# A two-layer transformer kernel: another order of sums and quantisations in its prologue, conversions moved within chunk 0, and some waits reordered

## The edit

Staging gets a sixth float32 buffer, laid over the first halves of the four ring buffers (in four pieces). All 16 units are summed first (W1, W2, with W2's units 0 and 1 summed as the first of their matrix), and then all 16 are quantised; `total` for both matrices runs between. Two units of the matrix that is quantised first, and all 8 of the other, are loaded again: 26 loads. `LOADS` and `PREP` name the matrices by index: 1 is W2, 0 is W1. The two ternary units are converted to `wb` by transfers ahead of the quantised stores, and VectorE subtracts 1 from them in the ring as before. Of the conversions within f1 of chunk 0 two of four remain, one is dropped behind the q projection, and others are put at the k/v/r stage and the chunk's end. In all chunks some waits and steps stand in another order.

```diff
-    ring = [sb(f"ring{i}", [128, U], BF16) for i in range(RING)]
+    rings = sb("ring", [128, RING * U], BF16)
+    ring = [rings[:, i * U:(i + 1) * U] for i in range(RING)]
...
-    more = {36: 1}
+    more = {36: 1, 73: -1}
...
-        return 4 <= k < FIRST and (KVR <= loads[k] < FV or k in (TN_AT, TN_AT + 1))
+        return 4 <= k < FIRST and KVR <= loads[k] < FV
...
-    def stage_of(ld):
-        return {19: 0, 20: 1, 21: 2}.get(ld, ld % 5)
+    LOADS = ([(1, n) for n in range(8)] + [(0, n) for n in range(8)] + [(0, 0), (0, 1)] + [(1, n) for n in range(8)])
+    STAGES = [0, 1, 2, 3, 4, 5, 0, 1, 2, 3, 5, 4, 0, 1, 2, 3, 5, 4, 0, 1, 2, 3, 4, 0, 1, 2]
+    PREP = ([(1, 0, n, n) for n in range(8)] + [(0, 0, n, 8 + n) for n in range(8)]
+            + [(0, 1, n, 8 + n if n > 1 else 16 + n) for n in (2, 3, 4, 5, 6, 7, 0, 1)]
+            + [(1, 1, n, 18 + n) for n in range(8)])
...
-    P_AT = {51: (0, 0), 58: (0, 1)}
-    TOT_AT = {15: 0, 48: 1}
+    P_AT = {42: (0, 0), 52: (0, 1)}
+    TOT_AT = {33: (0, 2), 34: (1, 2)}
...
+            held = 2 if c < LAST else 3
             for un in range(8):
...
-                    take_bank(("wo", c, 1))
-                    wo(0, range(7))
-                    wo(1, range(7))
+                    for early in range(held):
+                        take_bank(("wo", c, early))
+                        wo(early, range(7))
...
             mix(p, xk, CMK)
+            mix(p, xv, CMV)
             if p and c < LAST:
                 tern_evac(c, 0, 3)
-            mix(p, xv, CMV)
...
-            if u == 41:
-                xq2(c, 1, 0)
-                xq2(c, 1, 1)
+            if u in (41, 43):
+                xq2(c, 1, u // 43)
...
-        for k in range(5, 24):
+        for k in range(5, 16):
             prep(k)
+        total(0)
+        total(1)
         z_sum(0, 0)
         normed(0, 0, 0)
-        s_evac(0)
-        for k in range(24, 32):
+        for k in range(16, 32):
             prep(k)
...
                 oc, m = q // 3, q % 3
+                if q == 3:
+                    after(c, 39)
                 if m == 0 and oc:
                     den(c, oc - 1)
...
-            src = wt[k - TN_AT] if k in (TN_AT, TN_AT + 1) else wc[loads[k]]
-            e.dma_start(out=ring[k % RING][:], in_=src).then_inc(s_wp[k % RING], 16)
+            e.dma_start(out=ring[k % RING][:], in_=wc[loads[k]]).then_inc(s_wp[k % RING], 16)
...
-        for o in range(16):
+        for i in range(2):
+            e.dma_start(out=wb[TN + i], in_=wt[i]).then_inc(s_tc[i], 16)
+        for o, j in enumerate(QUANTS):
             e.wait_ge(s_pq, o + 1)
...
-                if c == 0 and un in (3, 10, 17, 24) or c == 1 and un in (5, 15, 25):
+                if c == 0 and un in (7, 20) or c == 1 and un in (5, 15, 25):
                     cast(1)
...
                 cast_at(("u", 0, 0, 3))
-                cast_at(("q", 1, 1))
                 cast_at(("q", 1, 5))
...
-                wload(30)
-                wload(31)
                 wload(32)
...
-                if c == 1 and oc in (1, 4, 7):
+                if c == 0 and oc in (2, 4) or c == 1 and oc in (1, 4, 7):
                     cast(1)
...
+            if c == 0:
+                cast(1)
             for p in range(2):
                 store(c, p)
```

More of the change, by code:

```diff
@@ L97, in build_nc @@
     hs2 = sb("hs2", [128, 8], F32)
-    wsum = sb("wsum", [128, 20], F32)
+    wsum = sb("wsum", [128, 24], F32)
     wcol = sb("wcol", [128, 8], F32)
@@ L123, in build_nc @@
     vv = V[:].rearrange("q (r j d) -> q r j d", r=2, j=16)
-    stage = [x1[:], hqT[0].bitcast(F32), hqT[1].bitcast(F32), xA[1][:], H[:, 16384:24576].bitcast(F32)]
+    quarters = rings[:].bitcast(F32).rearrange("q (r h c) -> q r h c", r=4, h=2)[:, :, 0, :]
+    stage = [x1[:], hqT[0].bitcast(F32), hqT[1].bitcast(F32), xA[1][:], H[:, 16384:24576].bitcast(F32), quarters]
     pbuf = tmp[:, 0:2048].bitcast(BF16)
@@ L144, in build_nc @@
     s_cast = [sem(f"s_cast{u}") for u in range(W1)]
-    s_ld = [sem(f"s_ld{i}") for i in range(5)]
+    s_ld = [sem(f"s_ld{i}") for i in range(6)]
+    s_tc = [sem("s_tc0"), sem("s_tc1")]
     s_stg, s_tn, s_ts = sem("s_stg"), sem("s_tn"), [sem("s_ts0"), sem("s_ts1")]
@@ L195, in exps @@
         return (E0, G % 4 * 1024) if cc == 0 else (E, G % 2 * 1024)
-    def stage_of(ld):
-        return {19: 0, 20: 1, 21: 2}.get(ld, ld % 5)
+    LOADS = ([(1, n) for n in range(8)] + [(0, n) for n in range(8)] + [(0, 0), (0, 1)] + [(1, n) for n in range(8)])
[3 more added lines that the diff above has]
+            + [(1, 1, n, 18 + n) for n in range(8)])
+    PREPS, QUANTS = len(PREP), [8 * m + n for m, ps, n, ld in PREP if ps]
     def stage_turn(ld):
-        return sum(stage_of(n) == stage_of(ld) for n in range(ld + 1))
+        return sum(n == STAGES[ld] for n in STAGES[:ld + 1])
     def last_read(ld):
-        m, i = ld // 11, ld % 11
-        return 16 * m + (i if i < 3 else 5 + i) + 1
+        return max(k for k, p in enumerate(PREP) if p[3] == ld) + 1
     XN_AT = {(0, 3): 0, (1, 0): 1, (1, 1): 2, (1, 2): 3}
@@ L507, in tensor_prog @@
             if s in TOT_AT:
-                m = TOT_AT[s]
+                m, sums = TOT_AT[s]
                 ps = take_bank(("tot", m))
-                e.wait_ge(s_ws, m + 1)
-                done["tot", m] = mark(e.matmul(ps[:, 0:1], bass.AP(cst, 8, [[16, 128], [0, 128]]), wsum[:, 16 + m:17 + m], start=True, stop=True))
+                e.wait_ge(s_ws, sums)
+                done["tot", m] = mark(e.matmul(ps[:, 0:1], bass.AP(cst, 8, [[16, 128], [0, 128]]), wsum[:, 22 + m:23 + m], start=True, stop=True))
         for c in range(NCH):
@@ L653, in wo @@
                 return ins
+            held = 2 if c < LAST else 3
             for un in range(8):
                 hf = (un // 2) % 2
-                if un != 1:
-                    take_bank(("wo", c, un))
                 if un == 0:
                     e.wait_ge(s_rw, 8 * c + 7)
-                    take_bank(("wo", c, 1))
-                    wo(0, range(7))
-                    wo(1, range(7))
+                    for early in range(held):
+                        take_bank(("wo", c, early))
+                        wo(early, range(7))
                     e.wait_ge(s_rw, 8 * (c + 1))
-                done["wo", c, un] = mark(wo(un, range(7 if un < 2 else 0, 8)))
+                elif un >= held:
+                    take_bank(("wo", c, un))
+                done["wo", c, un] = mark(wo(un, range(7 if un < held else 0, 8)))
                 if un in (5, 7):
@@ L727, in wl_load @@
         def wl_load(k):
-            st_ = stage_of(k)
+            st_, (m, n) = STAGES[k], LOADS[k]
             if stage_turn(k) > 1:
-                e.wait_ge(s_stg, max(last_read(n) for n in range(k) if stage_of(n) == st_))
-            e.dma_start(out=stage[st_], in_=wl[8 * (k // 11) + (k % 11) % 8]).then_inc(s_ld[st_], 16)
+                e.wait_ge(s_stg, max(last_read(i) for i in range(k) if STAGES[i] == st_))
+            elif st_ == 5:
+                e.wait_ge(s_mm, done["q", 0, 7])
+            src = wl[8 * m + n]
+            if st_ == 5:
+                src = src.rearrange("q (r c) -> q r c", r=4)
+            e.dma_start(out=stage[st_], in_=src).then_inc(s_ld[st_], 16)
         e.wait_ge(s_wq[0], 16)
-        for k in range(19):
+        for k in range(len(LOADS)):
             wl_load(k)
         for k, unit in enumerate(loads):
-            if k == 6:
-                for n in range(19, 22):
-                    wl_load(n)
             if k < 2 or by_pool(k):
@@ L750, in sync_prog @@
             if W1 <= unit < TN and k < FIRST:
-                j = unit - W1
-                o = j // 8 * 8 + (j - 3) % 8
+                o = QUANTS.index(unit - W1)
                 e.wait_ge(s_pst[o % 4], 16 * (o // 4 + 1))
             if unit >= TN and k < FIRST:
-                e.wait_ge(s_ts[unit - TN], 16)
+                e.wait_ge((s_tc if k in (TN_AT, TN_AT + 1) else s_ts)[unit - TN], 16)
             if W1 <= unit < TN:
@@ L897, in scalar_prog @@
             else:
-                e.wait_ge(s_stg, max(last_read(n) for n in range(22) if stage_of(n) in (1, 2)))
+                e.wait_ge(s_stg, max(last_read(n) for n in range(len(LOADS)) if STAGES[n] in (1, 2)))
             for un in range(32):
@@ L1442, in after @@
                 step(c + 1, s)
-        def prep(k):
[L1446 to L1484, removed]
@@ new lines, in total @@
+        def total(m):
+            t_wait(("tot", m))
+            ps_, read = place(("tot", m))
+            own(e.tensor_scalar(wcol[:, W_S1 + m:W_S1 + m + 1], ps_[:, 0:1], 1.0 / (FF * D), 1e-5,
+                                ALU.mult, ALU.max))
+            join()
+            own(e.tensor_scalar(wcol[:, C_MW1 + m:C_MW1 + m + 1], wcol[:, W_S1 + m:W_S1 + m + 1],
+                                1.0 / 127.0, None, ALU.mult))
+            join()
+            e.reciprocal(wcol[:, W_S1 + m:W_S1 + m + 1],
```

(56 more changed lines are left out.)

## What the kernel has to compute

```python
def weight_quant(w):                       # both matrices of the first feed-forward layer
    scale = 1.0 / jnp.clip(jnp.mean(jnp.abs(w)), 1e-05)     # a mean over the whole matrix
    return jnp.clip(jnp.round(w * scale), -1.0, 1.0) / scale
# layer 0
xn = _layernorm(x)
x = x + attention(xn, wq, bq, wu, bu) + bitlinear(gelu(bitlinear(xn, w1, b1)), w2, b2)
# layer 1
xn = _layernorm(x)
x = x + rwkv_block(xn, Wk, Wv, Wr, Wo, Wfk, Wfv, Wfr) + act_quant(xn) @ (ternary - 1).T + bias
```

## Baseline

| what | value |
|---|---|
| time, median of 3 runs | 3702.87 us (3698.64 to 3817.31) |
| the profiled execution's own time | 3705.54 us |
| its span, slowest core (all: 3682.6 to 3704.0) | 3704.0 us |
| granted clock of the cores, share of full speed | 0.962 to 0.966 |
| busy TensorE / ScalarE / VectorE / GpSimd | 3522.0 / 2308.6 / 2225.6 / 1005.4 us |
| TensorE busy in 0 to 500 us | 416.1 us |

### Its profile

The page is one execution under the profiler, slowest core; times in us unless marked ns, Lnnn a source line. Parts: engine busy times, 40 slices in busy tenths (PEclk is TensorE's granted clock), DMA queues, the critical chain, the costliest instruction groups (busy, mean ns, idle before and its releaser), DMA issues.

```text
span 3704.0 us, 80676 instructions; the slowest of 8 cores (3682.6 to 3704.0 us)
## 1 busy us (share of the span) xinstructions
PE 3522.0 (95%) x26500; PEld 1737.4 (47%) x26500; DVE 2225.6 (60%) x3417; ACT 2308.6 (62%) x5481; POOL 1005.4 (27%) x1192
## 2 busy tenths in 40 slices
PE   6977899999999999999999999999999999999898
PEld 4434444454444544445444544445444454444443
DVE  6886465285653776366752866447763667537852
ACT  6964478455875578764785658755787547854130
POOL 2143221351214321341213512142213512034212
PEclk8569999999999999999999999999999999999999
DMA  8989756887736333453336343363335533363445
GB/s 234 298 205 157 156 125 137 217 184 187 161 130 228 112 134 122 163 193 105 137 120 205 132 137 120 127 221 115 131 127 175 176 119 119 132 211 97 142 154 204
DMA packets 98272, 588.29 MB, mean 159 GB/s; under 512 B 11088, under 2 KB 11088, under 8 KB 47952
## 3 DMA queue, kind: packets, MB, share of 16 engines
q1 hardware_dynamic: 76752, 478.25, 39.4%
q0 software_dynamic: 21120, 104.88, 14.0%
HBM read 610.34 MB, written 58.72 MB: 181 GB/s over the span
## 4 chain that ended last, share of the span: by engine, by line
PE 78%; DVE 8%; DMA 5%; issue 4%; ACT 3%; POOL 1%; DVEq 0%; ACTq 0%; SPq 0%; POOLq 0%
PE ps L693 12%; PE ps L710 12%; PE ps L521 11%; PE ps L561 11%; PE ps L338 6%; PE ps L321 6%; PE ps L596 6%; PE ps L378 3%; PE ps L650 3%; PE ps L536 3%; PE ps L304 2%; PE ps L680 2%; PE ps L580 2%; ACT E L778 2%; DMA ring<-wb 2%
## 5 line engine op out<-in xcount | busy, mean ns | idle before, releaser
L778 ACT ACTIVATE E<-ps,mcols 128x512 bf16<-128x512 f32 x1792 | 1207.0, 685 | 397.3 <-PE ps L338 395.1
L561 PE MATMUL ps<-ring,H 128*128 128x512 fp8e4 x2048 | 469.8, 382 | 16.6 <-DMA ring<-w 10.7
L710 PE MATMUL ps<-ring,H 128*128 128x512 bf16 x2048 | 462.8, 380 | 7.4 <-DMA ring<-wb 7.4
L521 PE MATMUL ps<-xqT,ring 128*128 128x512 bf16 x2048 | 451.1, 382 | 16.7 <-DVE tmp L1147 11.8
L693 PE MATMUL ps<-H,ring 128*128 128x512 bf16 x2048 | 464.0, 379 | 0.0
L321 PE MATMUL ps<-qpk 64*128 64x512 bf16 x2048 | 392.3, 404 | 14.0 <-ACT E L778 6.2
L778 ACT ACTIVATION_READ_ACCUMULATOR E<-ps,mcols 128x1 f32 x1792 | 363.9, 203 | 0.0
L1615 DVE TENSOR_TENSOR H<-tmp 128x512 bf16<-128x512 f32 x256 | 176.4, 689 | 284.7 <-ACT tmp L969 284.7
L1704 POOL TENSOR_TENSOR tmp<-tmp 128x512 f32<-128x512 f32 x248 | 315.8, 1273 | 110.6 <-ACT tmp L908 98.7
L338 PEld LDWEIGHTS ps<-V,E 128*128 128x128 bf16 x7168 | 234.3, 98 | 196.8 <-issue 195.1
L521 PEld LDWEIGHTS ps<-xqT,ring 128*128 128x128 fp8e4 x2048 | 200.3, 98 | 261.6 <-issue 27.0
(11 more groups left out here) (214 smaller groups left out, 4963.9 us busy)
## 6 DMA issues: line engine op xcount, KB each, us to landing
ring<-wb SPq DMA_DIRECT2D x314, 1024.0 KB, 5.4
ring<-w SPq DMA_DIRECT2D x192, 512.0 KB, 3.8
wb<-wc POOLq DMA_DIRECT2D x30, 1024.0 KB, 16.4
H<-wl SPq DMA_DIRECT2D x13, 2048.0 KB, 23.1
ring<-wc POOLq DMA_DIRECT2D x20, 1024.0 KB, 10.7
out<-xA POOLq DMA_DIRECT2D x32, 512.0 KB, 4.4
xA<-x POOLq DMA_DIRECT2D x28, 512.0 KB, 5.6
x<-wl SPq DMA_DIRECT2D x5, 2048.0 KB, 15.1
```

Source lines behind the costliest of these rows:

```text
L521: i = e.matmul(ps[:], ring8[w % RING][:, k * 512 + j * 128:k * 512 + j * 128 + 128], xqT[:, k * 512:(k + 1) * 512], start=(k == 0), stop=( ...
L561: ins = e.matmul(pss[i][:], hqT[p][:, fb * 256 + i * 128:fb * 256 + i * 128 + 128], ring8[w % RING][:, (fb % 8) * 512:(fb % 8) * 512 + 512 ...
L710: ins = e.matmul(pss[i][:], kkT[:, fb * 512 + t * 128:fb * 512 + t * 128 + 128], ring[w % RING][:, (fb % 8) * 512:(fb % 8) * 512 + 512], s ...
L778: e.activation(out=Eb[:, es + 512 * a:es + 512 * a + 512], in_=Sps[2 * (s % 2) + a][:], func=AF.Exp, scale=1.0 / 32.0, bias=mcols[:, 2 * p ...
```

## On the chip

Run time went up by 0.74%.

| | before | after |
|---|---|---|
| time, median | 3699.1 us | 3728.3 us |
| ratio, 95% interval | | 1.0074 (1.0045 to 1.0103) |
| the profiled execution's own time / span | 3705.54 / 3704.0 us | 3730.84 / 3729.3 us |
| TensorE busy | 3522.0 us | 3505.7 us |
| bytes moved | 588.29 MB | 598.77 MB |

The kernel became slower by 0.74%, some 28 us: the ratio gives 27, the two medians differ by 29. (Some executions of both kernels run with one die at a lower clock and are left out of every comparison here.)

What follows compares the result with a forecast made beforehand. TensorE was taken to bound the kernel, with ScalarE's exponentials and full transfers limiting the prologue. Waits won 28 us, loads cost 8, reordering won 5: 25 us off 3702.9, about 3678 us, range 3655 to 3706.

Steps and rivals of the forecast that it cites:

- TensorE's wait for the sum of W2: Before 500 us: the 5.4 us wait should go, both sums preceding step 33 and loads no longer standing behind W1's quantisations.
- half of the 11.8 us: First f1 product, waiting 11.8 us for VectorE: same work with fewer gaps there was taken to win 6 us.
- Four more loads: Before 500 us: 8.4 MB more, 26 us at 324 GB/s, mostly filling gaps in the loads, so 8 us charged.
- Half of the 23.9 us: Waits of u, q and f2 for transfers: fewer conversions between f1 and f2 and later quantised stores win 12 us.
- The ternary units' 5.0 us wait: Before 500 us: the 5.0 us wait for the ternary units should go, their conversion being made in the prologue.
- The reordered waits: Over the chunks: they act on 6.57 us idle per 400 us, some 50 us in all; a tenth, 5 us, won.
- The strongest way to the other side: Prologue: W2 reloads end the last quantisation up to 26 us later, TensorE waits; with 10 us won elsewhere, about 3719 us.

## Afterwards

### Why the prediction was wrong

It forecast 3678 us, 25 us below the 3702.9 us that it started from; the kernel takes 3728 us, where the kernel before takes 3699. The outcome has two causes of about 30 us each, partly covered by gains that were real. The new prologue costs 28 us: the same change with the old prologue takes 3700.2 us against 3728.3. One evacuation (VectorE's read of a product out of its bank, which frees the bank for another), put behind the mix of v in every chunk but the last, costs 31 us: with it alone put back, the changed kernel takes 3697.6 us. Against these stand some 12 us that the moved conversions save (3712.7 us with the reordered waits alone, 3700.2 with the conversions moved too), and what the other reordered waits save: with the evacuation back a middle chunk takes 427.3 us, and before the change it took 430.0. Added one upon the other, the reordered waits cost 13 us (3699.4 to 3712.7, the evacuation among them), the moved conversions gave 12 back (to 3700.2), and the new prologue cost 28 (to 3728.3). Undoing both losses at once was not tried, so whether they add up stays open.

Point by point:

- *TensorE's wait for the sum of W2 (5.4 us) goes, since both sums are there before step 33 of the attention, where it is needed now.* This step failed. It was argued from the order of the program, with no time for either side. The last sum was ready 33 us earlier than before (157.9 us, 191.1 before), but TensorE asked for it 43 us earlier, at step 33 instead of 48 (near 142 us, near 186 before), so the wait grew from 5.4 to 15.6 us. What made the sum late were the two ternary conversions, during which the transfers moved about 195 instead of 330 GB/s and VectorE waited 11.3 and 8.3 us for two units; with them moved away the sum was ready at 137.3 us and TensorE's wait was gone.
- *VectorE has the same work and fewer gaps, so half of the 11.8 us goes that f1, the first feed-forward product, waits for it.* This failed too. The work is the same, the gaps grew: VectorE reached the first f1 result at 276.5 instead of 253.0 us, and f1 waited 26.1 us. With all 16 units summed ahead of any quantisation, VectorE goes at the pace of the loads (about 6.1 us a unit without the conversions among them, of which a sum takes 4.4) and has no quantisation to fill the gaps with. Without the conversions it still came 11.2 us late (264.2), and 6.8 us of its idle time there was a wait for TensorE to reach the product of the mean.
- *Four more loads are worth 26 us at 324 GB/s, of which 8 are charged.* The term was too small. With the old prologue 91.9 MB had moved when the ternary stage of chunk 0 began, at 421 us; in the changed kernel it was 103.0 MB, at 449 us. The 28 us between them stay to the end. The 11 MB are the four loads (8.4 MB) and the ternary units' way through memory; at 324 GB/s they are 34 us. Taking VectorE's lateness or the queue's order alone away does not help: with the ternary conversions moved behind u, and the last quantisation 12 us earlier for it, the kernel took 3732.0 us, and with f1's first loads ahead of the last float32 loads 3738.4 us. What fits is that transfers limit most of the time up to that stage (their engines were busy for 0.87 of the 449 us), so that bytes are paid wherever they are put. That is argued from these runs and not isolated, and it does not hold throughout: from 150 to 168 us the changed kernel moved next to nothing. How the 28 us divide between the four loads, the ternary units and the order of the sums was not measured.
- *Half of the 23.9 us that q, u and f2 (the next chunk's projection, the attention output and the second feed-forward product) wait for transfers goes.* Right, and too careful: 4.6 us remain. With the conversions at their old places in the changed kernel these waits are 24.4 us again and the time is 9 to 15 us longer. The prediction left out the price at the new places, where the output product's wait rose from 3.7 to 11.9 us.
- *The ternary units' 5.0 us wait goes.* It stayed at 4.1 us. The conversion left the path, but the subtraction of 1 in the ring, which ends the wait, did not.
- *The reordered waits act on 6.57 us of idle per 400 us, and a tenth, 5 us, is won.* This step failed, and with its sign: alone they made the kernel 13 us slower. It priced the reordering by the idle time that was there and not by what it could add. The evacuation behind the mix of v gave TensorE a new wait of 2.8 to 3.2 us in each of seven chunks and, in most of them, a stretch at half clock behind it, together 4.6 us in a typical chunk of the slowest core (431.9 against 427.3 us).
- *The strongest way to the other side* named VectorE's lateness (up to 26 us, measured 23.4) and 3719 us. The mechanism was there; it was given too little weight, and the wait in every chunk was not seen.

### What to carry to other kernels

Price a moved evacuation by the bank that it frees: find the product that takes the bank next, and count the instructions that now stand ahead of the evacuation. A few microseconds in a loop body outweigh a prologue's gain, and a gap in TensorE's stream can cost more than its length, since the clock may fall with it. Where transfers limit a stretch, count the bytes up to its end; to move a transfer about inside it moved the wait here, and did not take it away. Where one engine's result meets another engine's step, write down the time of both sides: a result that comes earlier is waited for longer when the step moves ahead by more. And when two parts of a change act on the same stretch, a table of stage starts can show one as free that has used up what the other won: undo them one at a time.

### What the runs showed of the hardware

- Two transfers that convert int32 to bfloat16 from memory to memory kept the engines busy (nine tenths and more of each slice) while the rate fell from about 330 to 195 GB/s for some 30 us. They are on GpSimd's software queue, as all conversions here. The Trainium skill's page "DMA: Bandwidth & Descriptors", section "SWDGE vs HWDGE vs iDMA", says that a cast during a transfer is only to be had from that queue; the traces agree, as no conversion is issued elsewhere.
- One gap of 3.2 us in TensorE's stream went with a granted clock of 0.50 over the whole of 1375 to 1380 us (and 0.84 in the 5 us ahead of it). Such a fall is not certain, and not bound to that length. In the changed kernel all 40 middle chunks (the third to the seventh of each of the eight cores) have this gap, of 2.8 to 3.2 us, and 11 of them kept a clock of 1.00. Before the change a gap of 2.0 us in the same stage left the clock at 1.00 on the slowest core, and on core 0 a gap of 2.06 us went with 0.53 from 1781 to 1784 us.
- A fall of the clock need not cost time. Before the change 18 of the 40 middle chunks had one in this stage and took 429.8 to 430.0 us, and the 22 without one took 429.7 to 430.3 us. In the changed kernel the chunks with a fall took at least 1 us more (431.5 to 433.2 against 430.1 to 430.5).
